# A graph network's first edge stage: one merged product, whole-tile one-hots, and more batches placed by TensorE

### What does this kernel compute?

```python
# layer 0: messages in both directions over each edge, with edge features of 64
src_bi = concatenate([src, tgt]); tgt_bi = concatenate([tgt, src])
mi = concatenate([x[src_bi], x[tgt_bi], ef_bi], 1)
h = relu(layernorm(mi @ msg_w1 + msg_b1)) @ msg_w2 + msg_b2
agg = segment_sum(h, tgt_bi)
# layer 1, the part that needs no features: softmax of the edge weights by source node
p = exp(e - segment_max(e, src)[src]);  p / segment_sum(p, src)[src]
```

### What does the change do?

The one-hot of the target moves into rows 64 to 126 of the tile that holds the edge features, and the 63 table rows it selects from into rows 64 to 126 of a weight tile, one for each batch (four tiles in turn, row 127 is the bias). One product, 128 deep, replaces the two. The table window starts at the batch's first target instead of the pair's. VectorE scales all 8 half rows of a batch in one `tensor_tensor`; ScalarE no longer scales. The one-hots of a pair (`OL`, `eq`) and their product (`RH`) are one instruction each over 8 chunks, and the node counts use `eq`. TensorE places every fourth batch (44 in all) instead of every seventh (26); its 14 steps for two placed batches go into 16 half turns of the pipeline instead of 14 turns. The last 20 batches are all scattered by GpSimd (14 before).

```diff
-        wcol = sb("wcol", [NG])
-        d0I = sb("d0I", [NG], I32)
+        wcol = sb("wcol", [NBAT])
+        d0I = sb("d0I", [NBAT], I32)
...
-                center(e, We[0:65, 0:P], P, 65, 2)
-                e.tensor_copy(We[0:65, P:2 * P], We[0:65, 0:P])
+                center(e, We[:, 0:P], P, P, 2)
+                e.tensor_copy(We[:, P:2 * P], We[:, 0:P])
...
-                e.tensor_scalar(out_w, rel, float(P), None, ALU.is_ge).then_inc(own.sem, own.up())
+                e.tensor_scalar(out_w, rel, float(WIN), None, ALU.is_ge).then_inc(own.sem, own.up())
...
-                e.tensor_scalar(small[:, 12, 0:1], pcol[:, :], -float(NPAD), None, ALU.add).then_inc(own.sem, own.up())
+                e.tensor_scalar(small[:, 12, 0:1], pcol[:, :], -float(NPAD + 64 + MID), None, ALU.add)
+                e.tensor_scalar(cols[:, 7:8], pcol[:, :], float(NPAD + 64 + WIN), None, ALU.is_lt
+                                ).then_inc(own.sem, own.up())
                 e.wait_ge(own.sem, own.n)
-                e.tensor_scalar(wcol[:, :], d0B, small[:, 12, 0:1], -float(MID), ALU.add, ALU.add)
+                e.tensor_scalar(wcol[:, :], d0B, small[:, 12, 0:1], cols[:, 7:8], ALU.add, ALU.mult)
...
+                self.turns = [4 * M * k // 14 for k in range(14)]
...
-            def at(self, i):
-
-                s, u = divmod(i - self.first, 2 * self.M)
-                return (s, u) if 0 <= s < self.n // 2 and u < 14 else (None, None)
+            def at(self, t):
+
+                s, u = divmod(t - 2 * self.first, 4 * self.M)
+                if not 0 <= s < self.n // 2 or u not in self.turns:
+                    return None, None
+                return s, self.turns.index(u)
...
-            pk = Spread(7, 26)
+            pk = Spread(4, 44)
...
-            Tw = [arena.get(2 * P) for _ in range(2)]
-            OT = [arena.get(CB * P) for _ in range(2)]
+            NT = 4
+            Wt = [arena.get(2 * P) for _ in range(NT)]
...
-                e.dma_start(dR[g % 2], grow(dH, g)).then_inc(ld_d.of(g), 16)
-                v = e.value_load(d0I[0:1, g:g + 1], min_val=0, max_val=NPAD - 1)
-                e.dma_start(Tw[g % 2][:, 0:P], T0[bass.ds(v, P), P:2 * P]).then_inc(ld_t.of(g), 16)
-                e.dma_start(Tw[g % 2][:, P:2 * P], T0[bass.ds(v, P), 0:P]).then_inc(ld_t.of(g), 16)
+                e.dma_start(dR[g % 2][64:P, :], dH[g * GE:(g + 1) * GE].rearrange("(a n) -> a n", a=1).to_broadcast([64, GE])
+                            ).then_inc(ld_d.of(g), 16)
+
+            def sp_near(e, b):
+                if b >= NT:
+                    e.wait_ge(C.of(0), C.at(b - NT))
+                if b == 0:
+                    e.wait_ge(s_wt, 1)
+                w = Wt[b % NT][64:64 + WIN, :]
+                v = e.value_load(d0I[0:1, b:b + 1], min_val=0, max_val=NPAD - 1)
+                e.dma_start(w[:, 0:P], T0[bass.ds(v, WIN), P:2 * P]).then_inc(ld_t.of(b), 16)
+                e.dma_start(w[:, P:2 * P], T0[bass.ds(v, WIN), 0:P]).then_inc(ld_t.of(b), 16)
...
-                    e.wait_ge(ld_t.of(g), ld_t.at(g))
+                e.wait_ge(ld_t.of(b), ld_t.at(b))
                 e.wait_ge(OTd.of(0), OTd.at(b))
                 if b >= 1:
                     e.wait_ge(t_.of(0), t_.at(b - 1))
                 for c in range(CB):
-                    e.matmul(psC[:, c * 2 * P:(c + 1) * 2 * P], eT[g % 2][0:65, h0 + c * P:h0 + (c + 1) * P],
-                             We[0:65, :], start=True, stop=False)
-                    ins = e.matmul(psC[:, c * 2 * P:(c + 1) * 2 * P], OT[b % 2][:, c * P:(c + 1) * P], Tw[g % 2],
-                                   start=False, stop=True)
+                    ins = e.matmul(psC[:, c * 2 * P:(c + 1) * 2 * P], eT[g % 2][:, h0 + c * P:h0 + (c + 1) * P], Wt[b % NT],
+                                   start=True, stop=True)
                 ins.then_inc(C.of(0), 1)
...
                         pe_B(e, i - 7)
+                    pk.pe_step(e, 2 * i)
                     if 0 <= i - 2 < NBAT:
                         pe_C(e, i - 2)
                     if 0 <= i - 5 < NBAT + 2 and i % 2:
                         pe_Z(e, (i - 7) // 2)
                     if i - 7 in pk.turn_of:
                         pe_SS(e, i - 7)
-                    pk.pe_step(e, i)
+                    pk.pe_step(e, 2 * i + 1)
...
-                for k in range(C2 - ND):
-                    ins = e.tensor_scalar(t[:, k, :], t[:, k, :], rst[g % 3][:, o + k:o + k + 1], None, ALU.mult)
-                ins.then_inc(D.of(0), 1)
+                e.tensor_tensor(t, t, bf(rst[g % 3][:, o:o + C2], P), ALU.mult).then_inc(D.of(0), 1)
...
-                for c in range(C2):
-                    k = C2 * g + c
-                    e.tensor_scalar(OL[:, c, :], iotaf[:, :], loF[:, k:k + 1], None, ALU.is_equal)
+                e.tensor_tensor(eq, bc(iotaf[:, 0:NBLK], C2), bf(hiF[:, C2 * g:C2 * g + C2], NBLK), ALU.is_equal)
+                e.tensor_tensor(OL, bc(iotaf[:, :], C2), bf(loF[:, C2 * g:C2 * g + C2], P), ALU.is_equal)
                 e.wait_ge(A1.of(0), A1.at(2 * g))
                 e.wait_ge(ex.of(0), ex.at(b))
                 e.tensor_tensor(first[:, :, 0], fst, mg[g % 4], ALU.mult)
                 e.tensor_tensor(first[:, :, 1], fst, sg[g % 4], ALU.mult).then_inc(A1.of(0), 1)
                 e.wait_ge(A1.of(0), A1.at(2 * g + 1))
-                for c in range(C2):
-                    k = C2 * g + c
-                    ins = e.scalar_tensor_tensor(out=RH[:, c, :, :], in0=bc(iotaf[:, 0:NBLK], 2), scalar=hiF[:, k:k + 1],
-                                                 in1=bf(first[:, c, :], NBLK), op0=ALU.is_equal, op1=ALU.mult)
-                j = pk.of_group(g)
-                if j is not None:
-                    for c in range(CB):
-                        k = CB * pk.by_pe[j] + c
-                        ins = e.tensor_scalar(pk.hot[:, c, :], iotaf[:, 0:NBLK], hiF[:, k:k + 1], None, ALU.is_equal)
+                ins = e.tensor_tensor(RH, eq.unsqueeze(2).to_broadcast([P, C2, 2, NBLK]),
+                                      first.unsqueeze(3).to_broadcast([P, C2, 2, NBLK]), ALU.mult)
                 ins.then_inc(RHd.of(0), 1)
...
-                e.tensor_scalar(OT[b % 2], dR[g % 2][:, h0:h0 + CB * P], wcol[:, g:g + 1], None, ALU.is_equal
-                                ).then_inc(OTd.of(0), 1)
+                if b >= 4:
+                    e.wait_ge(C.of(0), C.at(b - 4))
+                e.tensor_scalar(eT[g % 2][64:P, h0:h0 + CB * P], dR[g % 2][64:P, h0:h0 + CB * P], cols[64:P, 7:8],
+                                wcol[64:P, b:b + 1], ALU.mult, ALU.is_equal).then_inc(OTd.of(0), 1)
...
+                for t in Wt:
+                    ins = e.tensor_copy(t, We[:, :])
+                ins.then_inc(s_wt, 1)
...
                     pk.dve_cut_3(e, i - 9)
+                    pk.dve_onehot(e, 2 * i)
                     if 0 <= i - 3 < NBAT:
                         dve_S2(e, i - 3)
+                    pk.dve_flush(e, 2 * i + 1, accT, st_zero)
...
-            def act_Da(e, b):
-                g, o = b // 2, b % 2 * C2
-                e.wait_ge(rs.of(0), rs.at(g * (RS + 1) + RS))
-                t = Gs[b % NR].rearrange("p c (h f) -> p (c h) f", h=2)
-                for k in range(C2 - ND, C2):
-                    ins = e.activation(t[:, k, :], t[:, k, :], ACT.Copy, scale=rst[g % 3][:, o + k:o + k + 1])
-                ins.then_inc(Da.of(0), 1)
```

More of the change, by code:

```diff
@@ L34 @@
 HALF = ((0, 16), (16, NBLK))
+WIN = 63
 F32 = mybir.dt.float32
@@ L200, in dram @@
             return nc.dram_tensor(name, shape, dt).ap()
-        AW = 41240
+        AW = 41048
         arena = Arena(sb("arena", [AW]), AW)
@@ L348, in edge_lists @@
             loI, hiI = arena.get(NCH, dt=I32), arena.get(NCH, dt=I32)
-            d0B, rel, out_w = arena.get(NG), arena.get(NG, 8), arena.get(NG, 8)
+            d0B, rel, out_w = arena.get(NBAT), arena.get(NBAT, CB), arena.get(NBAT, CB)
             arena.at = mark
@@ L529, in sp @@
                 e.dma_start(beta[:, :], row(A["L1_gnn_beta"], 1)).then_inc(ld_m.of(0), 16)
+                e.wait_ge(s_const, 1)
                 e.dma_start(We[0:64, 0:P], w1[2 * P:2 * P + 64, :]).then_inc(ld_m.of(0), 16)
-                e.dma_start(We[64:65, 0:P], A["L0_gnn_msg_b1"].rearrange("(a n) -> a n", a=1)).then_inc(ld_m.of(0), 16)
+                e.dma_start(We[127:128, 0:P], A["L0_gnn_msg_b1"].rearrange("(a n) -> a n", a=1)).then_inc(ld_m.of(0), 16)
                 e.dma_start(srcI[:, :], A["srcC"][:, :]).then_inc(ld_m.of(0), 16)
@@ L538, in sp @@
                 stored = T0[0:NPAD, :].rearrange("(b p) d -> p b d", p=P)
-                e.wait_ge(s_const, 10)
+                e.wait_ge(s_const, 11)
                 e.dma_start(T0[NPAD:TR, :].rearrange("p (a n) -> p a n", n=P), bc(zrow[:, 0:P], 2)).then_inc(s_table, 16)
@@ L562, in pe @@
             def pe(e):
-                e.wait_ge(s_const, 8)
+                e.wait_ge(s_const, 9)
```

(58 more changed lines are left out.)

### What does the profiler show before the change?

How to read it: one execution, slowest core, us unless ns; L and a number is a source line. 1 busy time by engine, 2 the same in 40 slices (tenths; PEclk the granted TensorE clock), 3 DMA queues, 4 the chain that set the end, 5 groups by cost and what they waited for, 6 DMA issues and landing times.

```text
span 5464.4 us, 94648 instructions
## 1 busy us (share of the span) xinstructions
PE 4670.8 (85%) x27053; PEld 3382.7 (62%) x27130; DVE 4594.4 (84%) x13376; ACT 3623.8 (66%) x12260; POOL 4076.9 (75%) x3716
## 2 busy tenths in 40 slices
PE   4899999999999999995888888488888886998995
PEld 3777777777777777764555555355555554554553
DVE  5999999999999999985888888687888877777776
ACT  4777777777777777762777777266776763555553
POOL 4788888888888888884777777577777764777776
PEclk7889998999999999897999999799999998999997
DMA  6767777777666666663677777467766662555553
GB/s 220 148 160 180 179 176 179 182 174 184 160 153 159 157 154 160 155 111 94 191 205 195 202 197 197 136 210 213 212 209 211 211 188 83 158 158 161 157 157 111
DMA packets 636916, 935.13 MB, mean 171 GB/s; under 512 B 105224, under 2 KB 346114, under 8 KB 635730
## 3 DMA queue, kind: packets, MB, share of 16 engines
q1 hardware_dynamic: 416690, 580.51, 34.0%
q0 software_dynamic: 219680, 348.31, 31.0%
HBM read 613.49 MB, written 314.95 MB: 170 GB/s over the span
## 4 chain that ended last, share of the span: by engine, by line
POOL 50%; issue 21%; PE 12%; DVE 8%; DMA 6%; ACT 2%; POOLq 0%; DVEq 0%; SPq 0%; ACTq 0%
POOL arena L1787 25%; POOL tab L1405 13%; POOL arena L1429 12%; DMA tab<-arena 3%; DMA arena<-T,srcI 3%; PE PS L2313 2%; PE PS L1974 2%; PE PS L2291 1%; PE PS L1749 1%; PE PS L2303 1%; PE PS L2304 1%; DVE arena L2347 1%; PE PS L1018 0%; ACT arena L2380 0%; POOL arena L1469 0%
## 5 line engine op out<-in xcount | busy, mean ns | idle before, releaser
L1787 POOL DMA_INDIRECT arena<-T,srcI x2112 | 2019.7, 956 | 797.1 <-issue 627.8
L1405 POOL DMA_INDIRECT tab<-arena x680 | 1121.9, 1650 | 235.7 <-issue 202.1
L1429 POOL DMA_INDIRECT arena<-T,srcI x784 | 800.5, 1021 | 272.9 <-issue 233.4
L1774 DVE TENSOR_TENSOR_SCAN arena<-arena,PS 128x512 f32<-128x512 bf16 x588 | 748.6, 1273 | 169.1 <-PE PS L2625 81.7
L1758 ACT ACTIVATE arena<-PS 128x512 f32<-128x512 f32 x588 | 347.9, 592 | 624.6 <-PE PS L1749 624.6
L1854 DVE TENSOR_SCALAR arena<-PS,nodeid 128x512 bf16<-128x512 f32 x908 | 627.6, 739 | 75.3 <-PE PS L1835 75.3
L2607 PE MATMUL PS<-arena 128*128 128x512 bf16 x2323 | 550.4, 384 | 4.4 <-issue 0.4
L1018 PE MATMUL PS<-We,arena 65*128 65x256 f32 x1568 | 490.1, 394 | 64.1 <-DVE arena L1078 51.7
L1974 PE MATMUL PS<-arena 128*128 128x396 bf16 x2800 | 537.4, 349 | 8.2 <-DVE arena L1854 6.9
L809 PE MATMUL PS<-arena 128*128 128x448 bf16 x2184 | 533.5, 403 | 0.8 <-DVE arena L824 0.8
L1365 ACT ACTIVATE arena<-arena 128x128 bf16<-128x128 f32 x1568 | 459.5, 300 | 40.8 <-DVE arena L1078 40.8
(11 more groups left out here) (321 smaller groups left out, 10937.7 us busy)
## 6 DMA issues: line engine op xcount, KB each, us to landing
H<-arena SPq DMA_DIRECT2D x784, 256.0 KB, 2.8
arena<-keepR SPq DMA_DIRECT2D x294, 256.0 KB, 4.6
arena<-wF SPq DMA_DIRECT2D x98, 512.0 KB, 5.4
arena<-T,srcI POOLq DMA_INDIRECT x2896, 3.7
arena<-in_ea64T SPq DMA_DIRECT2D x98, 256.0 KB
arena<-sH SPq DMA_DIRECT2D x98, 256.0 KB, 4.8
arena<-dH SPq DMA_DIRECT2D x98, 256.0 KB
arena<-S SPq DMA_DIRECT2D x98, 256.0 KB
```

Of the source, the lines that this page charges most:

```text
L1405: e.indirect_dma_start(out=tabs[k % KT], out_offset=at_rows(iA[b % 10][:, c:c + 1]), in_=X2[n % 3][:, c, :], in_offset=None, compute_op=AL ...
L1429: e.indirect_dma_start(out=Gs[b % NR][:, c, :], out_offset=None, in_=T0, in_offset=at_rows(srcI[:, CB * b + c:CB * b + c + 1])).then_inc(g ...
L1774: ins = e.tensor_tensor_scan(s[b % n][:, h, :], kR[g % 6][:, h0:h0 + CB * P], src[h], s[(b - 1) % n][:, h, CB * P - 1:CB * P] if b else in ...
L1787: e.indirect_dma_start(out=dst[:, c, :], out_offset=None, in_=T_tab, in_offset=at_rows(srcI[:, CB * b + c:CB * b + c + 1])).then_inc(gs.of ...
```

### How long did it take before?

| quantity | before |
|---|---|
| median of three | 5475.12 us (5474.07 to 5487.44) |
| the profiled execution's own time | 5466.3 us |
| span of the profiled execution | 5464.4 us |
| mean granted TensorE clock (share of full speed) | 0.916 |
| busy share of the span: TensorE, VectorE, ScalarE, GpSimd | 85%, 84%, 66%, 75% |

### What happened to the run time?

The edit cost 4.6% of the run time.

The changed kernel takes 5728.49 us (median of eight, 5721.86 to 5733.61) where the kernel before takes 5474.6: a ratio of 1.0461 (95% interval 1.045 to 1.0473). It is slower by 254 us; 5445 was forecast.

A forecast was written before the change was run, and what follows sets the result against it. VectorE becomes the limit at 11.65 us a batch; with remaining idle time, 11.83 us for about 176 batches gains 32 us, the last 20 cost 7, leaving 25 to 35 net: 5445 us, range 5395 to 5505.

The forecast's parts named there:

- GpSimd set the pace before: First edge stage: GpSimd's indirect transfers and their issue time fill 2132 of 2150 us, 12.01 us a batch.
- placing 18 more batches frees it: GpSimd loses 18 of 170 scattered batches: 143 us, 0.85 us a batch, which alone would give 11.2 us.
- The work: Per batch, VectorE gains 0.4 us on 11.27, so 11.65; TensorE loses 2.4 for a product, gains 2.2 for placing.
- a placed batch: TensorE's placing: each placed batch brings it 20.5 us; a quarter instead of a seventh of them adds 2.2 us.
- Whole-tile one-hots: VectorE's one-hots fall from 1.73 to about 1.2 us a pair; with the pair's product, 0.58 us given back.
- VectorE's idle time would shrink: Of VectorE's idle 0.7 us, most waits for TensorE and ScalarE, themselves held up by scatters, and should shrink.
- The other side: Three engines stay coupled, VectorE keeps 0.7 us idle: 12.35 us a batch, 5540 us; milder 12.15, 5505; chance of slower 0.21.
- TensorE as slightly lighter: TensorE loses one of two products, 2.4 us a batch, gains 2.2 us of placing, and ends slightly lighter.
- GpSimd's prices as fixed: GpSimd in the first edge stage: a gather costs 1.33 us with its issue time, a scatter 1.98 us.

### Why was the prediction wrong?

It forecast 5445 us, slightly faster, and the kernel takes 5728. The loss comes mainly from where the new steps and their adds stand: VectorE waits 1.3 us a batch for TensorE's steps, where it waited next to nothing before, and with that wait taken away the kernel took 5543.5 us.

**That GpSimd set the pace before, and that placing 18 more batches frees it: right.** Before, its transfers and their issue filled 2132 of 2150 us. Now it waits 358.8 of 2200 us for data.

**The work: nearly right.** VectorE was put at 11.65 us a batch and is busy 11.9 (351 of every 400 us, at 13.6 us a batch), so 0.3 us more; TensorE's merged product takes 307.5 / 162 = 1.9 us a batch in place of 4.9; a placed batch costs TensorE 20.6 us, 20.5 forecast. Whole-tile one-hots took 1.22 us for a pair of batches, 1.2 forecast.

**That VectorE's idle time would shrink, as TensorE and ScalarE, for which it waited, were held up by scatters: the step that failed.** It grew from 0.7 to 1.7 us a batch. 1.3 of that is a wait that hardly existed before: its add of a placed piece waits for TensorE's step. In each turn of the pipeline's loop an engine does its share of one batch; TensorE's odd turns also hold the sums and counts of a pair of batches, VectorE's even turns the pair's one-hots and maxima. Two facts of the program make a ring of it. TensorE begins a turn with transposes that need VectorE's scan, the end of VectorE's turn; and all pieces go through one PSUM bank, so two steps of twelve products each fill the bank, VectorE adds the piece, and only then can the next piece's step start. Odd turns of TensorE are heavy (14.75 us before, even ones 8.75), and so are even turns of VectorE. Before, all adds stood at the top of VectorE's odd turns, behind TensorE's light turn, and waited 0.2 us in all. The change puts 14 steps into 16 half turns, eight of them ahead of the product, and with them four of the seven adds into VectorE's even turns. There they wait for TensorE's heavy odd turn, 10.6 us in eight turns, while those in odd turns wait 0.0. The heavy turns of both engines now follow one another instead of overlapping, 27.3 us for two batches. The largest wait of VectorE before, 66.9 of 2150 us, was a sign of the same coupling: it stood in even turns alone, and was for the source sums of TensorE's heavy odd turn. The idle time did not shrink without the ring either: with ScalarE copying each piece out of the bank, so that VectorE never waits for a step, VectorE was busy 11.9 and idle 0.65 us a batch, and the kernel took 5543.5 us, above the top of the range (5505).

**The main cause, in numbers.** The new placing alone, put into the old kernel, made it 8.6% slower (5940.7 us, one execution); the rest of the change takes 212 us of that back. Placing every seventh batch again in the changed kernel, which also moves all steps ahead of the product, saved 203 us (5525.9). Taking the wait for the step off VectorE, by a copy on ScalarE and with no work left out, saved 185 (5543.5): that is most of the 254, and the other 69 go with VectorE's larger load, at which it is 95% busy. And with every seventh batch, small instructions and split scaling, moving the steps from ahead of the product back to the end of the turn, and their adds to the top of VectorE's odd turns, took the kernel from 5655 to 5435 us, with the same instructions in another order. Of VectorE's waits that this removed, about two thirds were not for a step: in 1600 us it had waited 98.7 us for TensorE's source sums, which stand behind the step in the same turn, and 50.3 for steps; 9.1 and 0 were left. So the main cause is the order of steps and adds, made worse by their number: the engines wait for one another, and the sum of the work accounts for the smaller part.

**The other side, which the prediction named as three coupled engines at 12.15 to 12.35 us a batch: the right mechanism, at a tenth to a fifth of its loss a batch (0.15 to 0.35 of 1.6 us).** It was given as leftover idle time of VectorE and not as a path. Its upper time, 5540 us, is met by the kernel with the copy on ScalarE (5543.5), where VectorE did keep 0.65 us idle; there the number fits, as there is no ring. Walking the ring once, in the trace of the kernel before, gives an estimate of it: TensorE's odd turn, 14.75 us, less 2.4 for a product and plus 2.9 for a second step (12 products of 0.244 us), then the add, 0.6, and VectorE's even turn from there to the end of its scan, 10.5 without its waits: 26.4 us for two batches, 13.2 a batch, and 13.6 were measured. GpSimd's two batches took 24.0.

**TensorE as slightly lighter: true of its work at a given clock, not of its turns.** Its clock was taken as fixed. In the changed kernel it idles for VectorE, and is then slower: it is busy 11.9 us a batch, 11.2 before, at a granted clock of 0.87 for 0.93. Waits ahead of odd turns of 2.0 us were followed by a granted clock of 1.00 in the next 3 us, those of 3.6 us by 0.50 (the lower level, 1.2 GHz) and those of 4.1 us by 0.61. Three steps in the list of TensorE's instructions, 12 equal products each:

```profile
1004.91 2.43 PE L816 MATMUL PS<-arena 128*128 128x448 bf16 x12
...
1017.79 3.96 PE L816 MATMUL PS<-arena 128*128 128x448 bf16 x12 [2.45 <-DVE arena L831]
...
1027.93 2.43 PE L816 MATMUL PS<-arena 128*128 128x448 bf16 x12
```

The middle one follows a wait and takes 1.5 us more; the clock granted in that time is in the last of these rows (PEclk, the third number from the end):

```profile
core 0: us, PE busy (x) PEld busy (x) DVE busy (x) ACT busy (x) POOL busy (x), PEclk, DMA share, GB/s
1015.00:1018.00 3.00, 0.55 (x6) 0.25 (x4) 2.97 (x7) 3.00 (x12) 2.39 (x3) 1.00 0.45 79
1018.00:1021.00 3.00, 3.00 (x11) 1.33 (x10) 2.93 (x14) 1.19 (x9) 2.35 (x3) 0.59 0.60 202
```

The Trainium skill, "TensorE: Matmul & The Clock Gate", section "HAM oscillation — how this bites in real kernels", describes such a loop: a wait lets the clock fall and the next piece of work starts slow. The trace agrees, with 0.59 behind a wait of 2.45 us. Leaving out 1.1 us a batch of VectorE's work, seven of the eight scalings, showed what this is worth in the ring: TensorE's odd turns fell from 17.0 to 15.1 us at a clock of 0.93 for 0.87, and the kernel from 5728 to 5467 us. Filling TensorE's waits with small unused products raised the clock only to 0.89 (1000 to 1400 us) and left it at 0.65 behind the waits that remained, so its share of the 254 us isn't measured by itself. Alone it is not the cause: with every seventh batch placed and the steps at the end of the turn TensorE's clock was 0.88 (1000 to 1400 us), and the kernel took 5435 us.

**GpSimd's prices as fixed: off by some per cent.** A gather takes 1.06 us in the changed kernel (1.02 before), and 1.10 with every seventh batch placed. In that kernel gathers that overlap the whole-tile one-hot by over 0.3 us took 1.59 us in the mean (47 of them), the others 1.05 (469); before, the gathers beside the small one-hots took 0.99. Beside VectorE's equally long add of the product, which has one of its two inputs in PSUM, they took 1.07 (43). The GpSimd rows of the kernel with every seventh batch placed around 1011.93, when such a one-hot of 1.22 us begins:

```profile
1007.45 0.99 POOL L1429 DMA_INDIRECT arena<-T,srcI  x1 [0.30 <-issue]
...
1010.71 1.81 POOL L1429 DMA_INDIRECT arena<-T,srcI  x1 [0.30 <-issue]
1012.83 1.92 POOL L1405 DMA_INDIRECT tab<-arena  x1 [0.30 <-issue]
1015.05 0.99 POOL L1429 DMA_INDIRECT arena<-T,srcI  x1 [0.30 <-issue]
```

The Trainium skill, "SBUF — State Buffer", section "Who interferes with whom", says that a VectorE instruction with two SBUF inputs contends with a GpSimd instruction that reads SBUF; the trace agrees, with 1.59 against 1.05 us: the one-hot has both inputs in SBUF, and a gather reads its row numbers from there. In the changed kernel GpSimd wasn't the limit, so this cost nothing there; with the ring open it could cap the gain; no run shows that.

**Open.** With every fourth batch placed, adds at the top of even turns wait 6.6 of the 10.6 us in eight turns and adds in the middle of even turns 3.9; an order with the adds in odd turns only was tried only with every seventh batch, and there together with the step's place, so how much of the 220 us belongs to the add and how much to the source sums isn't known.

### What carries over to other kernels?

When engines of a software pipeline wait for one another in both directions, busy shares near 90% don't say which of them is the limit: walk the ring of dependences once round, in the order in which each engine's turn has them, with the heavy turns where they fall, and compare that sum with the pace. A consumer's wait placed early in its turn for something that the producer makes late in its own turn, through a single buffer, puts the two in series; moving the steps within a turn, and their adds from a heavy turn to a light one, was worth 220 us here with every seventh batch placed. A step put early into a turn also delays all that stands behind it in that turn, and whoever waits for that. The merged product with the old placing is the part worth keeping: 5435 us, 0.5% under the kernel before (ratio 0.9948, 0.9931 to 0.9964).

### What did the runs show of the hardware that was not expected?

- The same TensorE instructions took 369 or 404 ns in the mean, in two kernels in which the engine waited at most 3.2 or 4.2 us between turns and had a granted clock of 0.93 or 0.87: a shorter VectorE path gives back more time than it loses itself (1.1 us a batch removed, 1.4 us gained).
- Nine products of 128x50 in f32 in a wait, 2.1 us, didn't keep the clock up: 0.65 in the 3 us behind the remaining 1.9 us of wait (in the mean), where waits of 2.0 us in the changed kernel, without them, were followed by 1.00.
- One VectorE instruction over 128x1024 f32 in place of eight over 128x128 took 1.22 us against 1.73, but lengthened a GpSimd gather beside it by 0.5 us; an add of the same size with one input in PSUM did not (1.07 us against 1.10).
